# A convolution kernel's 32 terms summed on TensorE in PSUM in place of a reduction on VectorE

### Which function is being tuned?

```python
    # embedding: 4096 tokens
    fine_emb = fine_embed_w[location_ids]
    cluster_logits = loc_to_cluster_w.T[location_ids] + loc_to_cluster_b
    cluster_dist = jax.nn.softmax(cluster_logits, axis=-1)
    coarse_emb = jnp.einsum('bsc,ch->bsh', cluster_dist, coarse_embed_w)
    h = jnp.concatenate([fine_emb, coarse_emb], axis=-1)
...
    # convolution along the sequence, u = _layernorm(h)
    A = A_real + 1j * A_imag
    dtA = delta[:, None] * A
    A_bar = jnp.exp(dtA)
    B_bar = (A_bar - 1.0) / A * B
    l = jnp.arange(L, dtype=jnp.float32)
    vand = jnp.exp(dtA[:, :, None] * l)
    K = jnp.einsum('dn,dnl->dl', C * B_bar, vand)
    Uf = jnp.fft.fft(u, n=n, axis=1)
    Kf = jnp.fft.fft(K, n=n, axis=-1)
    y = jnp.fft.ifft(Uf * Kf.T[None], axis=1)[:, :L].real
    h = h + y
```

### Which lines change?

VectorE writes the products with the term as the outer index, and no longer sums them. Per quarter of `K`, TensorE multiplies the 32 product blocks (128 channels by 128 positions, each as the stationary operand) by the identity and accumulates them in one PSUM region, which leaves the quarter summed and turned. The four transposes of `K` fall away. Quarters alternate between two product buffers, the second in the space of `terms`, which is used later. In TensorE's order the 32 matmuls of a group stand ahead of its softmax transposes.

```diff
-        prod = m.sbuf("prod", [P, NA // 4, NR, 2 * STATES])
-        K = m.sbuf("k", [P, SEQ])
+        prod = m.sbuf("prod", [P, 2 * STATES, NA // 4, NR])
...
+        odd_prod = terms[:, 0, 0:8, :].rearrange("p t (n a r) -> p (t n) a r", a=NA // 4, r=NR)
+        prods = (prod[:, :, :, :], odd_prod)
...
 # ScalarE, after its four groups
-            act.wait_ge(kT_psum, 1)
+            act.wait_ge(k_summed, GROUPS)
             nc.scalar.activation(KT[:, :, :], ps[:, 2, :], ACT.Copy).then_inc(kT_ready, 1)
...
 # TensorE
             for g in range(GROUPS):
+                pe.wait_ge(prod_ready, g + 1)
+                for n in range(2 * STATES):
+                    last = nc.tensor.matmul(ps[:, 2, g * D:(g + 1) * D], prods[g % 2][:, n, :, :].rearrange("p a r -> p (a r)"), ident[:, :],
+                                            start=(n == 0), stop=(n == 2 * STATES - 1))
+                last.then_inc(k_summed, 1)
                 pe.wait_ge(dist_ready, g + 1)
...
                 last.then_inc(coarse_done, 1)
-            pe.wait_ge(k_ready, 1)
-            for c in range(CHUNKS):
-                last = nc.tensor.transpose(ps[:, 2, c * P:(c + 1) * P], K[:, c * P:(c + 1) * P], ident[:, :])
-            last.then_inc(kT_psum, 1)
             pe.wait_ge(kT_ready, 1)
...
 # VectorE, per group q
-                shape = [P, NA // 4, NR, 2 * STATES]
-                a = rough[:, q * NA // 4:(q + 1) * NA // 4, :].rearrange("p a (b n) -> p a b n", b=1).broadcast_to(shape)
-                f = fine[:, :, :].rearrange("p (a r) n -> p a r n", a=1).broadcast_to(shape)
+                shape = [P, 2 * STATES, NA // 4, NR]
+                a = rough[:, q * NA // 4:(q + 1) * NA // 4, :].rearrange("p a (b n) -> p n a b", b=1).broadcast_to(shape)
+                f = fine[:, :, :].rearrange("p (a r) n -> p n a r", a=1).broadcast_to(shape)
...
-                own.link(V.tensor_tensor(prod[:, :, :, :], a, f, ALU.mult))
+                if q >= 2:
+                    dve.wait_ge(k_summed, q - 1)
+                V.tensor_tensor(prods[q % 2], a, f, ALU.mult).then_inc(prod_ready, 1)
...
-                last = V.tensor_reduce(K[:, q * P:(q + 1) * P], prod[:, :, :, :].rearrange("p a r n -> p (a r) n"), AX.X, ALU.add)
-                if q < 3:
-                    own.link(last)
-            last.then_inc(k_ready, 1)
```

More of the change, by code:

```diff
@@ L127, in embed_and_convolve @@
         Y = m.sbuf("y", [P, 2, SLOTS, 2, 512])
-        flat = prod[:, :, :, :].rearrange("p a r n -> p (a r n)")
+        flat = prod[:, :, :, :].rearrange("p n a r -> p (n a r)")
+        odd_prod = terms[:, 0, 0:8, :].rearrange("p t (n a r) -> p (t n) a r", a=NA // 4, r=NR)
+        prods = (prod[:, :, :, :], odd_prod)
         sums = lambda parity, n: flat[:, (4 * parity + n) * 512:(4 * parity + n + 1) * 512]
@@ L138, in embed_and_convolve @@
             "shifted", "exped", "dist_ready", "turned", "distT_ready", "coarse_done", "coarse_in_h"))
-        tanh_ready, mag_in, mag_ready, trig_in, trig_ready, k_ready, kT_psum, kT_ready, kf_psum, kf_ready = (
-            m.sem(n) for n in ("tanh_ready", "mag_in", "mag_ready", "trig_in", "trig_ready", "k_ready",
-                               "kT_psum", "kT_ready", "kf_psum", "kf_ready"))
+        tanh_ready, mag_in, mag_ready, trig_in, trig_ready, prod_ready, k_summed, kT_ready, kf_psum, kf_ready = (
+            m.sem(n) for n in ("tanh_ready", "mag_in", "mag_ready", "trig_in", "trig_ready", "prod_ready", "k_summed",
+                               "kT_ready", "kf_psum", "kf_ready"))
         u_ready = [m.sem(f"u_ready{half}") for half in range(2)]
```

### What does the profiler show before the change?

One profiled execution on the slowest core, in us unless ns is written; L12 is line 12 of the kernel. 1 busy time (PEld: TensorE's weight loads), 2 busy tenths in 40 slices (PEclk: granted clock), 3 DMA queues, 4 the chain that ended last, 5 costly groups with the idle time before them and its releaser, 6 DMA issues. The chain is left out here.

```text
span 1651.6 us, 30369 instructions
## 1 busy us (share of the span) xinstructions
PE 1399.7 (85%) x10956; PEld 779.3 (47%) x10956; DVE 1340.2 (81%) x2264; ACT 1025.8 (62%) x1359; POOL 420.0 (25%) x335
## 2 busy tenths in 40 slices
PE   0477367999999999999998689888988887769998
PEld 0333323444444444444444135554655555437776
DVE  8876769999999999999989668796778772658888
ACT  2110656666656566666665259887978897538886
POOL 7343200000000000000000347676766685200000
PEclk9988589999999999999999779999999999569999
DMA  3001231111011000011110332133113300100000
GB/s 92 16 0 41 78 47 42 28 33 33 20 26 26 21 25 27 20 26 27 25 21 1 78 77 50 31 78 78 46 35 77 78 2 2 52 1 14 13 13 13
DMA packets 64393, 58.41 MB, mean 35 GB/s; under 512 B 10320, under 2 KB 60304, under 8 KB 64272
## 3 DMA queue, kind: packets, MB, share of 16 engines
q1 hardware_dynamic: 63248, 54.64, 13.9%
q0 software_dynamic: 1024, 2.10, 0.5%
HBM read 29.25 MB, written 2.23 MB: 19 GB/s over the span
## 5 line engine op out<-in xcount | busy, mean ns | idle before, releaser
L856 PE MATMUL lstm_ps<-lstm_masked_x,routing_weight_parts 128*128 128x512 f16 x1488 | 362.7, 381 | 25.5 <-DVE lstm_masked_x L995 24.3
L929 ACT ACTIVATE lstm_gates<-lstm_ps,lstm_bias 128x1024 f32<-128x1024 f32 x248 | 272.7, 1108 | 162.4 <-PE lstm_ps L861 150.8
L1425 POOL TENSOR_TENSOR att_prob_parts<-att_prob,att_prob_parts 128x512 f16<-128x512 f32 x256 | 307.7, 1207 | 144.8 <-ACT att_prob_parts L1410 142.0
L861 PE MATMUL lstm_ps<-lstm_hidden_parts,routing_weight_parts 128*128 128x512 f16 x1344 | 326.6, 379 | 0.0
L1409 ACT ACTIVATE att_prob<-att_psS,att_prob_gain 128x512 f32<-128x512 f32 x256 | 189.7, 741 | 79.1 <-PE att_psS L1285 77.6
L856 PEld LDWEIGHTS lstm_ps<-lstm_masked_x,routing_weight_parts 128*128 128x128 f16 x1488 | 143.3, 98 | 194.5 <-DVE lstm_masked_x L995 27.6
L861 PEld LDWEIGHTS lstm_ps<-lstm_hidden_parts,routing_weight_parts 128*128 128x128 f16 x1344 | 131.5, 98 | 158.6
L1418 POOL MEMSET att_k_hi_ones<- 1x4096 f16 x2 | 7.0, 3504 | 738.9 <-POOLq L56 738.9
L1410 ACT ACTIVATE att_prob_parts<-att_psS,att_prob_gain 128x512 f16<-128x512 f32 x256 | 190.2, 743 | 0.0
L1462 DVE TENSOR_REDUCE att_max<-att_psM 128x1 f32<-128x512 f32 x256 | 163.4, 685 | 20.2 <-PE att_psM L1314 18.4
L1355 PEld LDWEIGHTS att_psV<-att_v_ones,att_prob_parts 128*128 128x128 f16 x3072 | 126.4, 99 | 87.5 <-POOL att_prob_parts L1425 40.4
(11 more groups left out here) (286 smaller groups left out, 2204.6 us busy)
## 6 DMA issues: line engine op xcount, KB each, us to landing
lstm_mask<-mask_rows SPq DMA_DIRECT2D x128, 128.0 KB, 3.9
att_q_twice<-att_qk SPq DMA_DIRECT2D x64, 128.0 KB, 2.4
att_k_parts<-att_qk SPq DMA_DIRECT2D x64, 128.0 KB, 2.4
att_q_lo_shift<-att_qk SPq DMA_DIRECT2D x32, 128.0 KB, 2.4
att_k_hi_ones<-att_qk SPq DMA_DIRECT2D x32, 128.0 KB, 2.4
scores_expert_weights<-in_Wi SPq DMA_DIRECT2D x8, 256.0 KB, 4.0
scores_expert_weights<-in_Wh SPq DMA_DIRECT2D x8, 256.0 KB, 3.8
routing_w<-in_we SPq DMA_DIRECT2D x16, 128.0 KB, 2.6
```

What stands on the lines that cost most here:

```text
L856: last = T.matmul(ps[:, (n - 1) % BANKS, k, :], wp[:, e, a, g * D:(g + 1) * D], xm[:, u % 2, k, b, :], start=x == 0, stop=first and x == 2)
L861: last = T.matmul(ps[:, (n - 1) % BANKS, k, :], wp[:, e, a, GD + g * D:GD + (g + 1) * D], hp[:, e, k, b, :], start=False, stop=x == 2)
L929: A.activation(gates[:, g, :, :], ps[:, (n - 1) % BANKS, :, :], ACT.Tanh if g == CELL else ACT.Sigmoid, bias=bias[:, at:at + 1], scale=1.0 ...
L1425: nc.gpsimd.tensor_tensor(pp[:, n % 4, LO, :], prob[:, n % 4, :], pp[:, n % 4, HI, :], ALU.subtract).then_inc(p_lo, 1)
```

### How long did it take before?

| what | before |
|---|---|
| median of three runs | 1650.46 us (1648.1 to 1651.09) |
| the profiled execution, its own time | 1653.38 us |
| span of its trace | 1651.6 us |
| granted TensorE clock, mean | 0.932 |
| PE (TensorE matmul) busy | 1399.7 us, 85% |
| DVE (VectorE) busy | 1340.2 us, 81% |
| ACT (ScalarE) busy | 1025.8 us, 62% |
| POOL (GpSimd) busy | 420.0 us, 25% |

### Faster or slower?

Change in run time: +0.98%.

The changed kernel takes 1665.74 us (median of 4 runs, 1665.1 to 1667.88) against 1650.10 us for the kernel before on the same chip: ratio 1.0098, 95% interval 1.0082 to 1.0113. It is 15.6 us slower.

The account below looks back on a forecast made before the run. TensorE was taken to bound the four groups: 14.6 us each from 27.5 us, ending at 86.0, 15.3 us later; 0.9 us back without K's transposes leaves 14.4 us. Forecast 1664.8 us, between 1659 and 1669.

Parts of the forecast that it names:

- the transform of K: After the four groups: starts at 87.4 instead of 72.9 us, and the rest follows in order, 14.4 us later.
- the pace: In the four groups: TensorE becomes the limit at 14.6 us a group; VectorE, 8.1 us, is ready ahead from the second.
- 0.336 us a matmul: TensorE's sums: priced like the transform of K's 24 matmuls in 8.06 us, clock at 1.00; 32 take 10.7 us.
- The price that was put aside: VectorE's products, read with a stride: if longer, only the first group would pay, up to 4 us more.
- The other side: TensorE's sums at 0.2 us a matmul: group 10.3 us, kernel about 1648 us; faster by over 0.2% had chance 0.04.
- the gain of the four transposes of K: Ahead of the transform of K: it starts about 1.35 us after the last group's end instead of 2.26, 0.9 us back.

### Why was the prediction right, and where its reasons were not?

The forecast was 1664.8 us between 1659 and 1669, slower with a chance of 0.93. Measured were 1665.7 us against 1650.1. The direction and the time were right, but two of the steps missed, with opposite signs, and the main cause was not named. That the time came within 1 us is luck. The matmuls were priced too high in every group (10.7 us for what took 7.4 to 9.4), and what that added stood in for gathers and products that the sum did not have: the transform of K was forecast at 87.4 us and started at 88.4.

**The main cause.** VectorE's product now reads its factor `fine` with a stride of 128 bytes and takes 7.1 us instead of 4.4. While it runs, GpSimd's gather issue stands still (6.8 to 7.6 us for one issue against 4.0). So the last group's rows are taken up at 66.8 us instead of 58.6. With the factors laid out so that they are read in order, the product took 4.42 us again and the kernel 1657.7 us, 8.1 us less. With plain loads in place of the gathers, and the slow product kept, it took 1653.9 us. The other, smaller part is the last group's sum on TensorE, 8.8 us that nothing hides. With the reads in order and one of 32 matmuls kept, the kernel took 1650.5 us, level with the one before; with one of 32 and the strided reads it took 1661.7. The two parts don't simply add up: the layout is worth 8.1 us with all matmuls kept and 11.2 us with one of 32.

**The step that failed first: the pace.** I had TensorE as the limit from the first group on, at 14.6 us a group, with VectorE ready ahead of it. The trace shows TensorE waiting 7.2 and 5.9 us for the third and fourth product, and VectorE waiting 5.0 and 6.2 us for gathered rows ahead of them. With 31 of 32 matmuls taken out the fourth group started only 0.3 us sooner, and the kernel still took 1661.7 us. I had checked VectorE's work of 8.1 us a group, but not what feeds it: the last gather was issued at 56.3 us in the kernel before and its rows wanted at 58.6. If rows can be used 1.6 us after their issue, as in the changed kernel, that left about 0.7 us to gain. Only without the gathers did TensorE come near to setting the pace: with plain loads it waited for a product once after the first, 2.7 us.

**The step that failed second: 0.336 us a matmul.** I took the mean of 24 matmuls (8.06 us) and held it for the full clock, since the granted-clock column read 1.00. The same stream had two paces. Stretches of the kernel before (length, PE, PEld, DVE, ACT, POOL, granted clock, DMA share, GB/s):

```profile
73.00:75.00 2.00, 2.00 (x9) 2.00 (x10) 2.00 (x11) 0.00 (x0) 0.00 (x0) 1.00 0.00 0
...
79.00:81.00 2.00, 1.99 (x18) 1.80 (x17) 0.00 (x0) 0.00 (x0) 0.00 (x0) 1.00 0.00 0
```

Nine records in 2 us, then 18 in 2 us, both under a column of 1.00. The records start 0.213 us apart up to 78.0 us and 0.112 us apart from there on, and the trace's first record of the clock is at 78.1 us: ahead of it the trace holds no clock at all, and the column's 1.00 says nothing. So f32 matmuls of 0.22 us did stand in the trace of the kernel before. Stretches of the changed kernel show the same step with the column moving:

```profile
59.00:62.00 3.00, 2.87 (x13) 2.88 (x14) 1.56 (x4) 0.00 (x0) 2.39 (x3) 0.51 0.08 22
62.00:65.00 3.00, 3.00 (x29) 3.00 (x28) 0.00 (x0) 0.00 (x0) 2.39 (x3) 1.00 0.24 66
```

After an idle of 7.2 us TensorE starts at 0.51, the 1.2 GHz level, with 13 records in 3 us. It then goes to 1.00, 2.4 GHz, with 29 records, 0.21 us for a matmul of two records. The sums took 7.4 to 9.4 us a group, not 10.7. The Trainium skill, "TensorE: Matmul & The Clock Gate", section "Seeing it yourself", warns that the clock events in a trace have been seen to be unreliable and wants them cross-checked against a model of what cold matmuls cost. Here the recorded event itself agrees with the pace (78.1 against 78.0 us); what misled was the stretch ahead of it, equal in the column and half in pace.

**The price that was put aside.** I had said that a strided product would cost only the first group, up to 4 us. Its size was 2.7 us each time, but it was paid at every group, through the gathers, and again in the last group. The Trainium skill, "SBUF — State Buffer", section "Door 1: The DMA port swizzle", says that SBUF is laid out in 16-byte lines and that an access which goes to a new line each time pays a penalty; this trace agrees, with 7.13 us at a stride of 128 bytes and 4.42 us in order of address. The same page of the Trainium skill, section "Who interferes with whom", says that a VectorE instruction with two inputs in SBUF contends with a GpSimd instruction that reads SBUF and that a reduction doesn't contend; this trace agrees, with a gather issue of 4.0 us under the product and of 0.94 us under the reduction, if the issue reads its indices from SBUF, which no run separates. The same section of the Trainium skill infers that a two-input product leaves the making of DMA descriptors on GpSimd alone; for these gathers the measurement says otherwise.

**The other side.** The strongest way to a faster kernel was put at matmuls of 0.2 us, which would have brought 1648 us. The matmuls did run at 0.21 to 0.22 us for most of each group, and the kernel did not get faster: the gathers and the slow products stood ahead of them. Even without the sums, and with fast products, it only came level.

**What held.** The work that TensorE adds in the last group is exposed ahead of the softmax products, because of its place in TensorE's order, and the rest of the program follows later by that delay. So did the gain of the four transposes of K, about 1 us.

### What carries over to other kernels?

Before moving work off the engine that looks busy without a gap, look at what feeds it: here 17.6 us of VectorE's sums lay in the shadow of the gather issues, and the last group could start only about 0.7 us sooner without them. When a layout is turned for the consumer, price the producer's reads in the new order; 2.7 us for each product came from the stride alone. A longer instruction on VectorE can cost another engine its time, so look at which rows of GpSimd end together with it.

### What did the runs show of the hardware?

- A two-input f32 VectorE product of 4096 elements in each partition took 4.42 us with its reads in order and 7.13 us with one factor read at a stride of 128 bytes, with GpSimd idle too (7.14 to 7.35 us). That is 0.66 us more for 1000 elements.
- Writing at such a stride cost the same per element: the two products that fill `fine` (512 elements) took 1.03 us each instead of 0.69, and the first that fills `rough` (256 elements, a stride of 64 bytes) 0.59 instead of 0.42: again 0.66 us more for 1000 elements.
- An indirect gather issue of 0.94 to 1.4 us that meets a VectorE product ends 0.8 us behind the product's end (28.30 after 27.49, 31.09 after 30.26). It is not slowed in proportion but held for the rest of the instruction.
- The granted-clock column read 1.00 in stretches in which TensorE's records came at half pace. In all six traces these lie ahead of the trace's first record of the clock, and within 0.1 us of it the records' spacing falls from 0.213 to 0.112 us (78.1 us in the kernel before, 34.7 us in the changed one). The column says nothing ahead of that record.
- More work kept TensorE at the higher level and sped up what came behind it: the transform of K took 8.06 us before, 7.51 and 8.00 us in the two kernels with one matmul of 32, and 5.62 us in the three with all 32.
